# Cross-attention and feed-forward unrolled with a new TensorE order, and the state-space residual and norm moved off VectorE

## The edit

The cross-attention and the feed-forward are written out over the sequences. TensorE loads its stationary operands straight from the tokens and the context, and the copies on GpSimd are gone. In the cross-attention the second half of the values goes through bank 6, behind the residual sum of the sequence before, and the scores of the sequence after next are split, one half behind each half of the transposes. In the feed-forward the gates of the next sequence run ahead of the output of this one. In the state-space block a matmul with the identity adds the residual to the output in PSUM, and ScalarE copies the sum back; ScalarE also makes x times the norm weight, keeps the reciprocal root in SBUF instead of PSUM, and GpSimd multiplies the two.

```diff
@@ cross_tensor
-            def scores(b, r):
-                nb = b + s["seqs"]
-                pe.wait_ge(s["xb"], nb + 1)
-                for t in range(2):
-                    pe.wait_ge(s["sub"], nb * 2 + (t + 1))
-                    for i in range(2):
-                        mm = nc.tensor.matmul(ps[:, 2 * t + i, :], xb[:, r, t * P:(t + 1) * P], kx[:, 8 * i:8 * i + 8, bass.ds(b * CTX, CTX)], start=True, stop=True)
-                    mm.then_inc(s["s_full"], 1)
-
-            def body(b, r, follow):
-                pe.wait_ge(s["ctxb"], nb + 1)
-                for k in range(2):
-                    pe.wait_ge(s["v_free"], nb * 2 + (k + 1))
-                    for o in range(2):
-                        mm = nc.tensor.matmul(ps[64 * o:64 * o + 64, 7, :], ctxb[:, r, :], vo[:, 4 * k:4 * k + 4, o, :], start=True, stop=True, skip_group_check=True)
-                    mm.then_inc(s["v_full"], 1)
-                for t in range(2):
-                    pe.wait_ge(s["scaled"], nb * 2 + (t + 1))
...
-                if follow == 2:
-                    scores(b + 2, r)
...
+            def scores(b, t):
                 nb = b + s["seqs"]
+                if b > 0:
+                    pe.wait_ge(s["sub"], nb * 2 + t - 1)
+                for i in range(2):
+                    mm = nc.tensor.matmul(ps[:, 2 * t + i, :], source(b)[:, t * P:(t + 1) * P], kx[:, 8 * i:8 * i + 8, b * CTX:(b + 1) * CTX], start=True, stop=True)
+                mm.then_inc(s["s_full"], 1)
+
+            def values(b, k, bank):
+                for o in range(2):
+                    mm = nc.tensor.matmul(ps[64 * o:64 * o + 64, bank, :], ctxT[:, b * CTX:(b + 1) * CTX], vo[:, 4 * k:4 * k + 4, o, :], start=True, stop=True, skip_group_check=True)
+                mm.then_inc(s["v_full"], 1)
...
             scores(0, 0)
-            scores(1, 1)
-            cross_loop(pe, body)
+            scores(0, 1)
+            for b in range(BATCH):
+                nb = b + s["seqs"]
+                if b > 0:
+                    pe.wait_ge(s["v_free"], nb * 2 - 1)
+                values(b, 0, 7)
+                if b > 0:
+                    pe.wait_ge(s["resid"], nb + 1)
+                values(b, 1, 6)
+                if b == 0:
+                    scores(1, 0)
+                    scores(1, 1)
+                for t in range(2):
+                    transposes(b, t)
+                    if b + 2 < BATCH:
+                        scores(b + 2, t)
+                outputs(b)
@@ cross_pool
-            def stationary(b, r):
-                nc.gpsimd.tensor_copy(B["xb"][:, r, :], source(b)).then_inc(s["xb"], 1)
-                nc.gpsimd.tensor_copy(B["ctxb"][:, r, :], ctxT[:, bass.ds(b * CTX, CTX)]).then_inc(s["ctxb"], 1)
...
@@ ff_tensor
-            with pe.Fori(0, BATCH) as b:
...
+            gates(0)
+            values(0)
+            for b in range(BATCH):
+                if b + 1 < BATCH:
+                    gates(b + 1)
+                outputs(b)
+                if b + 1 < BATCH:
+                    values(b + 1)
@@ mamba_tensor
                     for i in range(2):
-                        mm = nc.tensor.matmul(ps_front, w_o[:, i * P:(i + 1) * P], B["y"][:, p, i, :], start=(i == 0), stop=(i == 1))
-                    mm.then_inc(s["o_full"], 1)
+                        nc.tensor.matmul(ps_front, w_o[:, i * P:(i + 1) * P], B["y"][:, p, i, :], start=(i == 0), stop=False)
+                    nc.tensor.matmul(ps_front, ident[:], slot_of(slot), start=False, stop=True).then_inc(s["o_full"], 1)
@@ mamba_scalar
                 if n == 0:
                     act.wait_ge(s["resid"], g + 1)
                     nc.scalar.activation(B["sq"], slot_of(slot), ACT.Square).then_inc(s["sq"], 1)
+                    nc.scalar.activation(B["xw"], slot_of(slot), ACT.Copy, scale=layer_vector(l, V_NORM)).then_inc(s["xw"], 1)
                 if n == 1:
...
-                    nc.scalar.activation(ps_front, ps_front, ACT.Exp, scale=-0.5).then_inc(s["rs"], 1)
+                    nc.scalar.activation(B["sq"], ps_front, ACT.Exp, scale=-0.5).then_inc(s["rs"], 1)
...
+            def add(g, slot):
+
+                act.wait_ge(s["o_full"], g + 1)
+                act_copy(slot_of(slot), ps_front).then_inc(s["resid"], 1)
...
                         decay((n + 1) % STATES, g * STATES + (n + 1))
+                    if before is not None and n == SPLIT:
+                        add(before[0], before[2])
@@ mamba_vector
-                if n == 1:
-                    dve.wait_ge(s["rs"], g + 1)
-                    nc.vector.scalar_tensor_tensor(B["hn"][:, CONV - 1:], slot_of(slot), layer_vector(l, V_NORM), ps_front, ALU.mult, ALU.mult).then_inc(s["hn"], 1)
...
-                dve.wait_ge(s["o_full"], g + 1)
-                nc.vector.tensor_tensor(slot_of(slot), slot_of(slot), ps_front, ALU.add).then_inc(s["resid"], 1)
@@ mamba_pool
+                if n == 1 and g < 2:
+                    norm(g)
...
+            def norm(g):
+
+                pool.wait_ge(s["xw"], g + 1)
+                pool.wait_ge(s["rs"], g + 1)
+                nc.gpsimd.tensor_tensor(B["hn"][:, CONV - 1:], B["xw"], B["sq"], ALU.mult).then_inc(s["hn"], 1)
...
+                    if ahead is not None and n == SPLIT:
+                        norm(ahead[0])
```

More of the change, by code:

```diff
@@ L121, in program @@
                 "pt_full0 pt_full1 pt_free0 pt_free1 av ot wo res")
-        CROSS = ("foldm_full foldm_a foldm_d kx_full kx_a kx_d ctxb v_full v_free xb s_full max sub exp sum rinv scaled "
+        CROSS = ("foldm_full foldm_a foldm_d kx_full kx_a kx_d v_full v_free s_full max sub exp sum rinv scaled "
                  "pt_full0 pt_full1 pt_free0 pt_free1 y_full resid")
@@ L550, in cross_buffers, with cross_tensor @@
             return B
[L552 to L560, removed]
+        def cross_tensor(pe, s, groups, before, weights, source):
             B = cross_buffers()
@@ new lines, in transposes @@
+            def transposes(b, t):
+                nb = b + s["seqs"]
+                pe.wait_ge(s["scaled"], nb * 2 + t + 1)
+                for f, (full, freed) in enumerate(((s["pt_full0"], s["pt_free0"]), (s["pt_full1"], s["pt_free1"]))):
+                    if b > 0 or t > 0:
+                        pe.wait_ge(freed, nb * 2 + t)
+                    for i in range(4):
+                        g = 4 * f + i
+                        mm = nc.tensor.transpose(ps[:, 4 + f, i * P:(i + 1) * P], p[:, b % 2, t, 2 * g:2 * g + 2, :].rearrange("p h j -> p (h j)"), ident[:])
+                    mm.then_inc(full, 1)
@@ L608, in body, with outputs @@
+            def outputs(b):
+                nb = b + s["seqs"]
+                pe.wait_ge(s["v_free"], nb * 2 + 2)
+                pe.wait_ge(s["pt_free0"], nb * 2 + 2)
+                pe.wait_ge(s["pt_free1"], nb * 2 + 2)
                 for g in range(PAIRS):
@@ L622, in cross_scalar, with exps, values, turn @@
                 act_copy(B["kx"][:, h, :], ps[:, h % 4, :]).then_inc(s["kx_a"], 1)
-            def exps(b, r, t):
-                nb = b + s["seqs"]
-                act.wait_ge(s["sub"], nb * 2 + (t + 3))
-                e = B["p"][:, r, t, :, :].rearrange("p h j -> p (h j)")
+            def exps(b, t):
+                act.wait_ge(s["sub"], (b + s["seqs"]) * 2 + t + 1)
+                e = B["p"][:, b % 2, t, :, :].rearrange("p h j -> p (h j)")
                 nc.scalar.activation(e, e, ACT.Exp).then_inc(s["exp"], 1)
[L629 to L633, removed]
-                for t in range(2):
[L635 to L642, removed]
+            def values(b, k, bank):
+                act.wait_ge(s["v_full"], (b + s["seqs"]) * 2 + k + 1)
+                act_copy(B["v"][:, 4 * k:4 * k + 4, :].rearrange("p g c -> p (g c)"), ps[:, bank, :]).then_inc(s["v_free"], 1)
+            def turn(b, t):
+                act.wait_ge(s["pt_full1"], (b + s["seqs"]) * 2 + t + 1)
+                act_copy(B["pt"][:, 4:8, t * P:(t + 1) * P], ps[:, 5, :].rearrange("p (g t) -> p g t", g=4)).then_inc(s["pt_free1"], 1)
+            exps(0, 0)
+            exps(0, 1)
+            for b in range(BATCH):
+                values(b, 0, 7)
+                values(b, 1, 6)
+                for t in range(2):
+                    turn(b, t)
+                    if b + 1 < BATCH:
+                        exps(b + 1, t)
         def cross_vector(dve, s, groups, scale, bias):
@@ L650, in cross_vector, with shift @@
                 dve_copy(B["kx"][:, h, :], ps[:, h % 4, :]).then_inc(s["kx_d"], 1)
-            for c, n in ((s["v_free"], 1), (s["sub"], 2), (s["pt_free0"], 1), (s["pt_free1"], 1), (s["resid"], 1)) if s["first"] else ():
-                dve.sem_inc(c, n)
+            if s["first"]:
+                dve.sem_inc(s["resid"], 1)
             p, pt, mx, sm, ri = (B[n] for n in ("p", "pt", "max", "sum", "rinv"))
-            def shift(b, r, t):
+            def shift(b, t):
                 nb = b + s["seqs"]
@@ L663, in inverse @@
```

(109 more changed lines are left out.)

63 lines of the change are left out of this document (16 added, 47 removed).

## What the kernel has to compute

```python
def attention(x, ctx, wq, wk, wv, wo, bo):        # 16 heads; blocks 0, 1 and 3
    q, k, v = heads(x @ wq), heads(ctx @ wk), heads(ctx @ wv)
    attn = softmax(einsum('bhid,bhjd->bhij', q, k) * scale)
    return merge(einsum('bhij,bhjd->bhid', attn, v)) @ wo + bo

# blocks 0 and 3
x = x + attention(layer_norm(x), layer_norm(x), ...)
x = x + attention(layer_norm(x), context, ...)
a, gate = split(layer_norm(x) @ w1 + b1)
x = x + (a * gelu(gate)) @ w2 + b2

# block 2, four times: h is 8 sequences of 64 + 256 positions
xn = h * rsqrt(mean(h * h) + eps) * norm_w
xi, z = split(xn @ ip_w);  xi = silu(conv4(xi) + cb)
dt, Bm, Cm = split(xi @ xp_w);  dt = softplus(dt @ dtp_w + dtp_b)
state = exp(dt * A) * state + dt * Bm * xi           # 16 states for each channel, a scan over positions
h = h + ((sum(state * Cm) + xi * D) * silu(z)) @ op_w
```

## Where the time went without the edit

| what | us |
|---|---|
| median of three runs | 2542.04 (2541.23 to 2544.16) |
| the profiled execution: its time, and its span | 2538.56, 2536.8 |
| TensorE busy, share of the span | 2212.3, 87% |
| VectorE busy | 1976.7, 78% |
| ScalarE busy | 1353.3, 53% |
| GpSimd busy | 1418.5, 56% |
| VectorE idle ahead of the 512 scans (L1174), ahead of the 512 products (L1169) | 17.7, 7.7 |
| state-space block: first residual sum (L1156), last of 32 | 798.7, 1981.7 |
| GpSimd's big product (L1238): busy, idle ahead of it | 756.2, 191.0 |
| last feed-forward, one sequence: gates from, values from, output from, next gates from | 2501.82, 2503.63, 2505.36, 2507.11 |
| ScalarE's table load in that sequence: from, length | 2499.99, 1.28 |

### Profiler output for the unedited kernel

How to read it: one execution, slowest core, us unless ns; L and a number is a source line. 1 busy time by engine, 2 the same in 40 slices (tenths; PEclk the granted TensorE clock), 3 DMA queues, 4 the chain that set the end, 5 groups by cost and what they waited for, 6 DMA issues and landing times.

```text
span 2536.8 us, 36870 instructions
## 1 busy us (share of the span) xinstructions
PE 2212.3 (87%) x13356; PEld 1167.4 (46%) x13356; DVE 1976.7 (78%) x2323; ACT 1353.3 (53%) x2930; POOL 1418.5 (56%) x710
## 2 busy tenths in 40 slices
PE   7999988898768888888888888888887699999888
PEld 5666654464423333333333333333332366666456
DVE  4666647547459999999999999999999466665674
ACT  4545543343356665665666766656664355454334
POOL 2333323203257889887888888988787133333230
PEclk8999999999879999999999999999998799999999
DMA  3000020020000000000000000000000000000000
GB/s 121 1 1 1 1 77 0 0 78 0 11 1 1 1 1 7 13 1 1 1 7 13 1 1 1 7 3 1 1 1 1 1 1 1 1 1 1 1 0 17
DMA packets 9393, 24.04 MB, mean 9 GB/s; under 512 B 1360, under 2 KB 5808, under 8 KB 8208
## 3 DMA queue, kind: packets, MB, share of 16 engines
q1 hardware_dynamic: 9232, 21.87, 2.4%
HBM read 20.82 MB, written 1.05 MB: 9 GB/s over the span
## 4 chain that ended last, share of the span: by engine, by line
PE 55%; DVE 24%; issue 16%; ACT 3%; POOL 2%; DMA 0%; DVEq 0%; SPq 0%; POOLq 0%; ACTq 0%
DVE ps L1169 11%; DVE arena L1174 7%; PE ps L315 5%; PE ps L332 5%; PE ps L356 5%; PE ps L343 5%; PE ps L960 4%; PE ps L892 4%; PE ps L609 3%; PE ps L583 3%; PE ps L363 2%; PE ps L320 2%; PE ps L592 2%; PE ps L995 2%; PE ps L571 2%
## 5 line engine op out<-in xcount | busy, mean ns | idle before, releaser
L1238 POOL TENSOR_TENSOR arena<-arena 128x1280 f32<-128x1280 f32 x256 | 756.2, 2956 | 191.0 <-DVE arena L1174 190.0
L1174 DVE TENSOR_TENSOR_SCAN arena<-arena,ps 128x640 f32<-128x640 f32 x512 | 761.0, 1486 | 17.7
L960 PE MATMUL ps<-arena,rep 32*128 32x320 f32 x2048 | 430.4, 497 | 183.1 <-DVE arena L1174 174.0
L1107 ACT ACTIVATE arena<-ps 128x638 f32<-128x638 f32 x512 | 358.4, 700 | 398.7 <-PE ps L952 390.6
L530 POOL TENSOR_TENSOR arena<-arena 128x1024 f32<-128x1024 f32 x128 | 242.3, 1893 | 445.3 <-DVE arena L465 445.3
L952 PE MATMUL ps<-arena,rate 32*128 32x320 f32 x2048 | 431.1, 498 | 4.2 <-POOL arena L1220 4.2
L1169 DVE TENSOR_TENSOR ps<-ps,arena 128x640 f32<-128x640 f32 x512 | 416.1, 813 | 7.7 <-PE ps L960 7.4
L245 DVE COPY arena<-ps 128x512 f32<-128x512 f32 x448 | 296.8, 684 | 129.1 <-PE ps L356 73.2
L421 ACT ACTIVATE arena<-ps,arena 128x256 f32<-128x256 f32 x512 | 235.5, 472 | 274.1 <-DVE arena L459 274.1
L242 ACT ACTIVATE arena<-ps 128x512 f32<-128x512 f32 (+2 forms) x416 | 222.4, 535 | 279.7 <-PE ps L592 152.9
L960 PEld LDWEIGHTS ps<-arena,rep 32*128 32x128 f32 x2048 | 159.6, 189 | 456.0 <-DVE arena L1174 357.7
(11 more groups left out here) (145 smaller groups left out, 3236.4 us busy)
## 6 DMA issues: line engine op xcount, KB each, us to landing
bq<-in_bq SPq DMA_DIRECT2D x5, 1024.0 KB, 5.7
bo<-in_bo SPq DMA_DIRECT2D x3, 1024.0 KB, 9.1
m<-in_mtaps SPq DMA_DIRECT2D x4, 512.0 KB, 4.1
resid<-in_x SPq DMA_DIRECT2D x4, 256.0 KB, 4.7
wk<-in_wk SPq DMA_DIRECT2D x2, 512.0 KB, 4.5
wv<-in_wv SPq DMA_DIRECT2D x2, 512.0 KB, 7.3
wo<-in_wo SPq DMA_DIRECT2D x2, 512.0 KB, 8.5
wf<-in_wf SPq DMA_DIRECT2D x2, 512.0 KB, 8.9
```

What stands on the lines that cost most here:

```text
L960: mm = nc.tensor.matmul(ps_u(n, k), rep[rows, q * 8:q * 8 + 8, :].rearrange("p e n -> p (e n)"), B["u"][rows, p, i, :], start=True, stop=True)
L1107: nc.scalar.activation(B["da"][:, n % DEEP, :, 1:SEQ], ps_dt_pair[:, :, 1:SEQ], ACT.Exp).then_inc(s["da"], 1)
L1174: nc.vector.tensor_tensor_scan(whole(B["h"], n % HDEEP), whole(B["da"], n % DEEP), ps_dbu(n), 0.0, ALU.mult, ALU.add).then_inc(s["h"], 1)
L1238: nc.gpsimd.tensor_tensor(both, both, B["csb"][:, p:p + 1, :].to_broadcast([P, 4, SEQ]), ALU.mult).then_inc(s["hc"], 2)
```

## Expected

The prediction took VectorE to pace the state-space block and a chain over VectorE's shifts, scores and output to set the cross-attention; 26 - 1 + 15 + 2 = 42 us gained, so 2500 us, between 2488 and 2514.

## Timing with the edit

Change in run time: -1.7%.

The changed kernel takes 2499.27 us (median of four runs, 2498.97 to 2500.98) beside 2543.1 us of the kernel before; the ratio is 0.9829, 95% interval 0.9817 to 0.9842, which is 40 to 47 us. The two profiled executions differ by 37.6 us (span 2536.8 to 2499.2), and in them the stages can be measured; the other 6 us between the medians lie in executions without a trace and belong to no stage here. A cross-attention or a feed-forward is counted from the last residual sum of the stage ahead to its own last one, the state-space block from its first product (L1169 before, L1182 after) to its last.

What follows compares the result with a forecast made beforehand.

Steps and rivals of the forecast that it cites:

- VectorE sets the pace of the state-space block: State-space block: VectorE hardly idles ahead of its products and scans, so operations leaving it save 26 us in all.
- the price of its two operations: State-space block, VectorE: residual sum 0.38 us, norm product about 0.44 us; 0.82 us a sequence over 32 sequences, 26 us.
- its replacement fits into slack: State-space block: identity matmul adds half of 1.34 us, output ends at 1030.68; TensorE's next burst waits until 1031.56 anyway.
- The way to the other side that was feared: State-space block: ScalarE's wait holds burst and scan, 1 us more a sequence, 32 us lost, 2557 us; slower: chance 0.04.
- slack on GpSimd: State-space block: GpSimd, busy little more than half the span and idle 191 us ahead of its big product, has room.
- The cross-attention's term: Cross-attentions: closing TensorE's waits of 0.70 and 0.44 us gains 0.65 us for each of 24 sequences, about 15 us.
- the forecast's own 11.5: Cross-attention: estimated us a sequence, from 12.20, by the chain of VectorE's two shifts, half the scores and the output.
- The feed-forward's 2 us: Feed-forward: TensorE already runs back to back and ScalarE's table load is hidden, so only 2 us gained for 16 sequences.
- The longer way from residual to norm: State-space block entry: the longer way costs perhaps 1 us while the first sequences fill.

## Afterwards

### Why the forecast total held, and where its terms did not

The kernel took 2499.3 us where 2500 were forecast, and the cause of the gain of 44 us is in two stages: in the two profiles the state-space block is 22.0 us shorter and the cross-attentions are 18.9 us shorter. In the state-space block the residual sum and the norm product left VectorE's stream, and a regular sequence went from 38.47 to 37.60 us; with the sum alone put back it was 38.00 us, with the norm alone 38.07 us, so 0.40 and 0.47 us make the whole 0.87. In the cross-attentions a sequence went from 12.20 to 11.39 us; with both value halves through one bank again it was 11.98 us, with the scores behind the transposes 11.61 us, so 0.59 and 0.22 us make the whole 0.81. With the new cross-attentions and feed-forwards but the old state-space block the kernel took 2516.9 us, between 2499.3 of the changed kernel and 2542 of the one before beside it.

- That VectorE sets the pace of the state-space block was right, and so was the price of its two operations: 0.38 and 0.44 us were forecast, 0.40 and 0.47 measured, 27 us in all instead of 26.
- For the residual sum it was right that its replacement fits into slack. The way to the other side that was feared, ScalarE waiting for the sum ahead of the next decay and so holding the scan, did not come: ScalarE waited 1.05 us for the sum, and the scan still followed its product at once. For the norm product, slack on GpSimd was wrong, and this is the step of the forecast that failed. It rested on GpSimd being busy for little more than half the span and idle 191 us ahead of its big product. At a change of layer it has no slack: 5.6 us of the next layer's weights stand in its queue ahead of the norm, TensorE's convolution waits 4.95 us for it and then runs at a granted clock of 0.50 (1.2 GHz), and VectorE idles 5.30 us. The three sequences there went from 39.80 to 43.7 us, 14 us short of what the regular gain would have given. With the norm put ahead of the decay and skip matrices they took 40.6 us and the kernel 2490.4 us; with the norm back on VectorE they took 39.80 us and the kernel 2501.5 us (2498.5 to 2504.8), which these runs hardly tell from the changed kernel (2499.0 to 2501.0). So moving the norm gained 2 us by the medians, and with the residual sum on VectorE it cost 3 (2519.9 us with the norm on GpSimd, 2516.9 us with both on VectorE, from runs that overlap): nothing in sum. Of the two moves in the state-space block only the residual sum's gained: with the sum alone put back the kernel took 20.6 us longer, some 12 of them the sum's own 0.40 us a sequence.
- The block still came out 22 us shorter in the two profiles. The kernel before had lost some 10 us there, counted over its regular sequences, to stalls that the one after did not have: two of 2.5 to 2.7 us in which a VectorE operation stood behind one of GpSimd, and sequences, most of them 0.2 to 0.3 us longer, in which TensorE's granted clock was at 0.50 for a while (both below). With the same old code and new cross-attentions the block was 8.5 us shorter than before. No term of the forecast had this, and that part of the agreement is luck.
- The cross-attention's term was too small: 15 us forecast, 18.9 measured. A slip has part in it: 12.20 less the forecast's own 11.5 is 0.70 us and not 0.65, which makes 17 us over 24 sequences. The chain was the right one, residual sum, two shifts on VectorE, second half of the scores, output; its length was put at 11.5 us and is 11.39. The last two sequences of a stage, which were counted like the rest, gained more: the last one went from 9.9 to 8.86 us, the seventh from 12.4 to 10.29 us in two stages; in the third, where TensorE's clock fell (below), it went from 10.74 to 11.97 us.
- The feed-forward's 2 us did not come. A sequence went from 5.26 to 5.18 us, and the gates of the second sequence, which now run ahead of the first output, come back at the last sequence (5.3 to 3.57 us). But the head lost as much as the sequences gained: in the second feed-forward, after 4.04 us of waiting for the layer norm TensorE began at a granted clock of 0.50 (1.2 GHz) over its first 4.4 us, 0.59 over its first 4.0 us before, and the first four gate matmuls took 3.54 us to the start of the values, 2.97 before. In the run with both value halves through one bank, with this same feed-forward, the granted clock over the first gates and values was 0.67 instead of 0.56 to 0.58, and the two stages took 110.4 us instead of 112.4: there the 2 us came.
- The longer way from residual to norm at the entry of the block was put at 1 us, and the entry grew by 1.0 us (46.35 to 47.36). But with the whole old state-space block put back behind the new cross-attentions it still took 47.0 us, so only 0.4 us can be the longer way, and the agreement is luck.

The errors offset each other: the changes of layer cost 14 us that were not counted, the cross-attentions gave 4 more than counted, and the stalls of the kernel before some 10. With the feed-forward's 2 us that did not come, and 2 us more in the two self-attentions of the traced execution, this leads from 42 us to about 38, as the two profiles have it (37.6). The medians lie 44 us apart, and those 6 us more have no trace.

### What to carry to other kernels

Read the slack of the engine that is to take the work at the place where the work lands, not from its busy share: one queue of setup work in order, three times in the run, ate nearly the whole gain of the norm's move. And where two waits on an engine are closed, follow the chain that sets the period instead of adding the waits up: one wait of 0.76 us put back cost 0.22 us here.

### What the runs showed of the hardware that was not expected

The one VectorE operation of a sequence in which both tensor operands lie in SBUF (L1144 before, 128x640) takes 0.80 to 0.83 us in 29 of 32 sequences and 3.31 to 3.52 us in three, by who starts first. The timeline of the kernel before, in a usual sequence and in one of the three:

```profile
988.62 0.83 DVE L1144 SCALAR_TENSOR_TENSOR arena<-arena 128x640 f32<-128x640 f32 x1
...
988.74 3.47 POOL L1238 TENSOR_TENSOR arena<-arena 128x1280 f32<-128x1280 f32 x1 [0.22 <-DVE arena L1174]
```

```profile
1182.87 2.89 POOL L1238 TENSOR_TENSOR arena<-arena 128x1280 f32<-128x1280 f32 x1 [0.41 <-DVE arena L1174]
...
1182.93 3.52 DVE L1144 SCALAR_TENSOR_TENSOR arena<-arena 128x640 f32<-128x640 f32 x1 [0.20 <-issue]
```

Usually VectorE starts 0.1 to 0.2 us ahead, and GpSimd's product is stretched from 2.89 to 3.3 to 3.5 us. Where GpSimd starts 0.05 to 0.26 us ahead, its product keeps its 2.89 us, and VectorE's ends 0.68 us after it. The two sequences of the kernel before with such a case in mid-course took 41.8 us instead of 38.47. The kernel after and every kernel of the experiments have one such case, at the entry of the block, and no other. The Trainium skill, page SBUF — State Buffer, section Who interferes with whom, says that a VectorE instruction with two SBUF inputs contends with a GpSimd instruction that reads SBUF, and that the order of issue decides which of the two is blocked. The trace agrees, with 0.83 and 3.52 us for the same operation.

TensorE's clock fell in the middle of a stage, too: in the seventh sequence of the last cross-attention of the changed kernel, the granted clock was 0.68 over 5.3 us from 2425.7 (a mean of its two levels, 1.00 and 0.50), after waits of 0.76 and 1.88 us, and the output took 5.38 us; in the first cross-attention, after waits of 0.77 and 1.88 us, it stayed at 1.00 and the output took 3.69 us. What tells the two apart was not settled. In the state-space block of all eight kernels every regular sequence that took 0.2 us or more over its kernel's usual time had a stretch of 0.6 to 8.3 us at 0.50 in it, and every one at 1.00 throughout took the usual time to 0.03 us. The first two sequences, in which the block fills, are left out of this. What brought the clock down there is not shown.
